# Value products of a head in two bursts instead of three, and softmax sums inverted batch by batch in eighths

### Which function is being tuned?

```python
scores = einsum('bhqd,bhkd->bhqk', qh, kh) / sqrt(HD)          # B=8, H=12, S=1056, HD=8
scores = scores * causal + -10000.0 * (1.0 - causal)
weights = softmax(scores, axis=-1)
ctx = einsum('bhqk,bhkd->bhqd', weights, vh)
out = ctx.transpose(0, 2, 1, 3).reshape(b, s, DC) @ W_back @ W_proj + b_proj
h = h + out                                                      # then h + ffn(layernorm(h))
```

### What was edited?

The seven products of keys 8 to 2 form one burst of 2912 columns after chunk 7; keys 1 and 0 stay after chunk 2 of the next head. The sums of each batch are read back by eight DMAs into 96 partitions of 144 columns, inverted by one reciprocal, stored to DRAM by eight DMAs, and loaded again beside the context of that batch, as 12 partitions of 1152 columns. Seven of the eight batches are inverted inside the head loop, the last one in the last stage.

```diff
--- before.py
+++ after.py
-AV_AFTER = {5: (8, 7, 6, 5, 4), 8: (3, 2)}
+AV_AFTER = {7: (8, 7, 6, 5, 4, 3, 2)}
 BEHIND_AFTER = {2: (1, 0)}
...
+EIGHTHS = 2 * QT
+EIGHTH = SQ // EIGHTHS
+SUMS_AT, INVERSE_AT, STORE_AT = 3, 5, 8
...
+    r_dram = nc.dram_tensor("inverse_sums", (B, H, SQ), F32, kind="Internal").ap()
...
-        sums = sb("sums", [HEADS, QT, QW])
-        rsums = sb("rsums", [HEADS, SQ])
-        spread = sb("spread", [HEADS, B, CR])
+        sums = sb("sums", [EIGHTHS * H, EIGHTH])
+        rsums = sb("rsums", [EIGHTHS * H, EIGHTH])
+        inverse = sb("inverse", [H, RING2, SQ])
+        spread = sb("spread", [H, CR])
...
-            def load_sums(lo, hi, loaded):
-                sp.dma_start(sums[lo:hi], c_dram[lo:hi].rearrange("h (c r) t -> h r c t", c=QT)[:, HD]).then_inc(loaded, 16)
+            def load_sums(b):
+                for k in range(RING3):
+                    sp.wait_ge(av_stored[k], 16 * ((b + 1) * H // RING3))
+                for e in range(EIGHTHS):
+                    c, at = e // 2, e % 2 * EIGHTH
+                    sp.dma_start(sums[e * H:e * H + H], c_dram[b * H:b * H + H, 32 * c + HD, at:at + EIGHTH]
+                                 ).then_inc(sums_loaded, 16)
+
+            def store_inverse(b):
+                sp.wait_ge(rsums_ready, b + 1)
+                for e in range(EIGHTHS):
+                    sp.dma_start(r_dram[b, :, e * EIGHTH:e * EIGHTH + EIGHTH], rsums[e * H:e * H + H]).then_inc(rsums_stored, 16)

             def load_context(b):
+                sp.wait_ge(rsums_stored, 16 * EIGHTHS * (b + 1))
+                sp.dma_start(inverse[:, b % RING2], r_dram[b]).then_inc(cx_loaded[b % RING2], 16)
...
-                    load_sums(0, CONTEXT_READY, sums_loaded)
...
+                if b and hh == SUMS_AT:
+                    load_sums(b - 1)
+                if b and hh == STORE_AT:
+                    store_inverse(b - 1)
                 if seq + LEAD - 1 < HEADS:
                     rows_to_queries(seq + LEAD - 1)
             context_out(HEADS - 1)
...
-            load_sums(CONTEXT_READY, HEADS, last_sums_loaded)
+            load_sums(B - 1)
             def stores_and_loads(i):
+                if i == 1:
+                    store_inverse(B - 1)
...
+            def inverse_sums(b):
+                dve.wait_ge(sums_loaded, 16 * EIGHTHS * (b + 1))
+                if b:
+                    dve.wait_ge(rsums_stored, 16 * EIGHTHS * b)
+                nc.vector.reciprocal(rsums[:], sums[:]).then_inc(rsums_ready, 1)
...
                     if which == 0 and u:
                         best_of_blocks(u - 1)
+                    if which == 0 and u >= H and u % H == INVERSE_AT + LEAD:
+                        inverse_sums(u // H - 1)
...
-            def inverse_sums(heads):
-                nc.vector.reciprocal(rsums[0:heads], sums[0:heads].rearrange("p c t -> p (c t)")).then_inc(rsums_ready, 1)
...
+                if i == 1:
+                    inverse_sums(B - 1)
...
-                    if (b, c) == (B - 1, 0):
-                        dve.wait_ge(last_sums_loaded, 16)
-                        dve.wait_ge(spread_done, b * QT)
-                        inverse_sums(HEADS)
                     normalise(b, c)
...
-            dve.wait_ge(sums_loaded, 16)
-            inverse_sums(CONTEXT_READY)
             dve.wait_ge(wsum_done, 1)
...
             def spread_sums(b, c):
-                heads = CONTEXT_READY if b < B - 1 else HEADS
-                pe.wait_ge(rsums_ready, 1 if b < B - 1 else 2)
+                pe.wait_ge(cx_loaded[b % RING2], 16 * (QT + 1) * (b // RING2 + 1))
...
-                mm(spreadP, spread[0:heads, b], rsums[0:heads, c * QW:c * QW + QW], start=True, stop=True
+                mm(spreadP, spread[:], inverse[:, b % RING2, c * QW:c * QW + QW], start=True, stop=True
                    ).then_inc(spread_done, 1)
```

More of the change, by code:

```diff
@@ L178 @@
 TAIL = HEADS - LEAD
-CONTEXT_READY = TAIL - TAIL % H
 def stores_of(b):
@@ L373, in early_fusion_kernel @@
         hB_loaded = [sem(f"hB_loaded{i}") for i in range(H_RING)]
-        sums_loaded, last_sums_loaded, rsums_ready = sem("sums_loaded"), sem("last_sums_loaded"), sem("rsums_ready")
+        sums_loaded, rsums_ready, rsums_stored = sem("sums_loaded"), sem("rsums_ready"), sem("rsums_stored")
         spread_done, cxn_ready = sem("spread_done"), sem("cxn_ready")
@@ L477, in _ @@
                 sp.dma_start(cxn[CR:CR + 1, k, S:SQ], row_of_ones[:, 0:SQ - S]).then_inc(late_loaded, 16)
-            sp.dma_start(spread[:], spread_rows.rearrange("b r c -> r b c")).then_inc(late_loaded, 16)
+            sp.dma_start(spread[:], spread_rows[0, 0:H]).then_inc(late_loaded, 16)
             sp.dma_start(w1f[:], w1).then_inc(late_loaded, 16)
@@ L573, in first_loads_of_c @@
                 if hh == H_RING + 1:
-                    for k in range(RING3):
-                        sp.wait_ge(av_stored[k], 16 * (CONTEXT_READY // RING3))
-                    load_sums(0, CONTEXT_READY, sums_loaded)
                     for b in range(RING2):
@@ L625, in _ @@
             context_out(HEADS - 1)
-            for k in range(RING3):
-                sp.wait_ge(av_stored[k], 16 * (HEADS // RING3))
-            load_sums(CONTEXT_READY, HEADS, last_sums_loaded)
+            load_sums(B - 1)
             def stores_and_loads(i):
+                if i == 1:
+                    store_inverse(B - 1)
                 if is_group(i):
@@ L1094, in normalise @@
                 if c == 0:
-                    dve.wait_ge(cx_loaded[k], 16 * QT * (b // RING2 + 1))
+                    dve.wait_ge(cx_loaded[k], 16 * (QT + 1) * (b // RING2 + 1))
                     if b >= RING2:
```

### Where does the old version spend its time?

How to read it: one execution, slowest core, us unless ns; L and a number is a source line. 1 busy time by engine, 2 the same in 40 slices (tenths; PEclk the granted TensorE clock), 3 DMA queues, 4 the chain that set the end, 5 groups by cost and what they waited for, 6 DMA issues and landing times.

```text
span 1208.1 us, 39265 instructions
## 1 busy us (share of the span) xinstructions
PE 1089.0 (90%) x15183; PEld 735.7 (61%) x15183; DVE 981.8 (81%) x2266; ACT 800.4 (66%) x1595; POOL 282.8 (23%) x901
## 2 busy tenths in 40 slices
PE   6869999989999999999999999999988777775775
PEld 5658888865666666665665666656644555554554
DVE  2435555559999999999999999999975999999995
ACT  0312112122888888888888888888855878875884
POOL 6001000011122122222212212221210343442451
PEclk9979999986999999999999999999988899998998
DMA  9367777741422404224132141331400122220101
GB/s 283 82 159 198 208 219 211 226 127 29 87 58 47 95 24 76 67 45 84 37 76 70 34 91 42 65 78 43 130 15 13 46 70 66 73 63 20 56 31 30
DMA packets 84718, 104.94 MB, mean 87 GB/s; under 512 B 18200, under 2 KB 72633, under 8 KB 82587
## 3 DMA queue, kind: packets, MB, share of 16 engines
q1 hardware_dynamic: 84450, 102.39, 33.2%
q0 software_dynamic: 96, 0.20, 0.0%
HBM read 64.03 MB, written 37.81 MB: 84 GB/s over the span
## 4 chain that ended last, share of the span: by engine, by line
PE 60%; DVE 26%; issue 7%; DMA 2%; SPq 2%; ACT 1%; POOL 1%; DVEq 0%; ACTq 0%; POOLq 0%
PE psum L1488 19%; PE psum L1459 11%; PE psum L1294 9%; DVE blocks L1067 8%; PE psum L1326 4%; PE psum L1420 4%; PE psum L1465 3%; DVE shared L1160 3%; DVE shared L1181 2%; PE psum L1332 2%; PE psum L1397 2%; DVE blocks L1061 2%; DVE shared L1188 1%; DVE bnC L1124 1%; DVE rsums L1087 1%
## 5 line engine op out<-in xcount | busy, mean ns | idle before, releaser
L921 ACT ACTIVATE shared<-psum 128x512 f32<-128x512 f32 x960 | 503.7, 578 | 71.8 <-PE psum L1459 35.8
L1067 DVE TENSOR_REDUCE blocks<-psum 128x4 f32<-128x512 f32 (+1 forms) x768 | 426.2, 615 | 0.0
L1459 PE MATMUL psum<-qs,ks 51*128 51x512 bf16 (+7 forms) x1728 | 325.4, 279 | 0.1
L1488 PE MATMUL psum<-shared,vs 128*9 128x160 f32 (+8 forms) x6144 | 284.2, 295 | 0.0
L1420 PE MATMUL psum<-ks,qs 51*128 51x512 bf16 (+1 forms) x960 | 227.7, 321 | 2.7
L1465 PE MATMUL psum<-below,halves 64*128 64x64 bf16 (+3 forms) x1920 | 206.6, 195 | 0.0
L1459 PEld LDWEIGHTS psum<-qs,ks 51*128 51x128 bf16 x1728 | 134.4, 94 | 111.9 <-ACT shared L921 73.0
L1488 PEld LDWEIGHTS psum<-shared,vs 128*9 128x9 f32 x6144 | 131.0, 90 | 56.3 <-issue 26.1
L1465 PEld LDWEIGHTS psum<-below,halves 64*128 64x128 bf16 x1920 | 150.3, 94 | 24.5 <-issue 0.7
L1061 DVE TENSOR_REDUCE blocks<-psum 128x4 f32<-128x512 f32 x192 | 132.9, 692 | 38.4 <-PE psum L1403 38.3
L1294 PE MATMUL psum<-shared 128*128 128x192 f32 x768 | 136.5, 337 | 23.1 <-DMA shared<-in_xT 19.7
(11 more groups left out here) (156 smaller groups left out, 1685.5 us busy)
## 6 DMA issues: line engine op xcount, KB each, us to landing
shared<-in_xT SPq DMA_DIRECT2D x15, 1536.0 KB, 8.6
context<-av SPq DMA_DIRECT2D x96, 118.1 KB, 1.9
qs<-q_parts SPq DMA_DIRECT2D x96, 99.0 KB
ks<-k_parts SPq DMA_DIRECT2D x96, 99.0 KB
embedded<-shared SPq DMA_DIRECT2D x16, 384.0 KB, 9.2
shared<-embedded SPq DMA_DIRECT2D x8, 768.0 KB, 5.0
q_parts<-shared SPq DMA_DIRECT2D x16, 288.0 KB, 2.7
k_parts<-shared SPq DMA_DIRECT2D x16, 288.0 KB, 3.7
```

Source lines behind the costliest of these rows:

```text
L921: nc.scalar.activation(w32[:, n * BANK:n * BANK + CHUNK_W[n]], s2P[(seq * NS2 + n) % RING3][:, 0:CHUNK_W[n]], ACT.Exp).then_inc(exp_done, 1)
L1067: nc.vector.tensor_reduce(blocks[:, x, at:at + many], by_block[:, 0:many], AX_X, ALU.max, negate=True).then_inc(s1_read, 1)
L1459: last = mm(place[:, at:at + w], kk[:, keys], q[:, P * j + a:P * j + a + w], start=True, stop=True, skip_group_check=True)
L1488: last = mm(place, value, mine, start=j == (NT if c == 0 else NT - 1), stop=True, skip_group_check=True)
```

### How long did it take before?

| | |
|---|---|
| time, median of 3 runs | 1213.82 us (1212.22 to 1216.53) |
| the profiled execution's own time | 1209.95 us |
| its span in the trace | 1208.1 us |
| PE (TensorE matmul) busy | 1089.0 us, 90% |
| DVE (VectorE) busy | 981.8 us, 81% |
| ACT (ScalarE) busy | 800.4 us, 66% |
| chain that ended last | PE 60%, DVE 26%, issue 7%, DMA 2%, SPq 2% |
| value products, line 1488 | 6144 matmuls, 284.2 us busy |

### What happened to the run time?

Run time went up by 4.2%.

The changed kernel takes 1265.28 us (median of 4 runs, 1262.90 to 1269.55), against 1213.02 us before in the same series: a ratio of 1.0416, 95% interval 1.0378 to 1.0454. It is slower by 52 us, where 15 us less had been forecast.

What follows compares the result with a forecast made beforehand. The prediction took TensorE to bound the head loop, with VectorE close behind. From 1213.8 us it took 12 for the merged burst and 7 for the reciprocals, and added 4 for DMAs: 1199 us, range 1184 to 1214 us.

Steps and rivals of the forecast that it cites:

- TensorE bounds the loop, with VectorE close behind it: Head loop, 300 to 880 us: TensorE busy 99.5 of 100 us, VectorE 93.9, ScalarE 88.3; one head every 6.1 us.
- A burst carries about 0.27 us beyond its columns, which a merged one saves: TensorE's value bursts: 1984 and 1472 columns took 1.08 and 0.87 us; one burst fewer could return 0.27 us a head.
- One burst fewer gives 0.12 us a head, 12 us in all, held down only by VectorE's idle time: Head loop: estimated minus 12 us over 96 heads, with VectorE's idle time capping the gain at about 0.37 us a head.
- The slower way: the long burst drains ScalarE's stock, 0.2 us a head: Head loop: 2912-column burst, about 1.55 us, empties three score banks; TensorE waits, 19 us lost, near 1230 us; slower, chance 0.15.
- The two reciprocals of 7.3 us are repaid by eight of 0.92 us: VectorE's inversions: minus 14.6 us for two large, plus 7.4 us for eight small, net minus 7 us.
- Nine more small DMAs behind the last head cost 4 us: SyncE's queue after the last head: eight small loads and one more of the inverses, plus 4 us.

### Why was the prediction wrong?

The main cause of the 52 us: in the new order TensorE makes five chunks of scores with no value product between them (chunks 3 to 7 of a head's ten), and the ring between it and ScalarE has three PSUM banks. The first three chunks of that run find a free bank. The last two, chunks 6 and 7, wait for the exponentials of the chunk three places back and start 0.06 us after they end. Against a run with a fourth bank these two waits are 0.25 and 0.34 us, and a head takes 6.71 us instead of 6.11. The schedule alone, put into the kernel before, cost 61 us (1274.6 against 1213.5).

What shows it: with ScalarE's and VectorE's work cut to half, the kernel before kept its 6.11 us a head, but the new order still took 6.44, as the three banks held TensorE up even then. With a fourth bank for the scores added to that, and row reductions cut further so that their three banks held nobody up, it took 6.13. The sum behind it is short. With four banks TensorE goes from the start of chunk 4 to that of chunk 7 in 0.83 us. Chunk 4 occupies its bank for 1.37 us, from its own start to the end of its exponentials, and for 1.16 us with half the work. With three banks chunk 7 needs that same bank: 1.37 + 0.06 - 0.83 = 0.60 us, as much as a head lost.

Why the old order didn't suffer: its bursts stood three to four chunks apart, and each burst gave ScalarE time to empty the banks for the chunks behind it, so that every chunk of an ordinary head started at least 0.31 us after its bank was free. A burst is the time in which the consumers catch up, as well as work.

Point by point:

- *TensorE bounds the loop, with VectorE close behind it.* Right for TensorE: halving ScalarE's work left the kernel before at 1213.9 us, and an ordinary head stayed at 6.11 us even with VectorE's halved as well. VectorE counts only in every fourth head, with text scores (7.31 to 6.90 us); the kernel went to 1198.8 us.
- *A burst carries about 0.27 us beyond its columns, which a merged one saves.* Wrong. From its first matmul to the next matmul of another kind, the merged burst took 1.63 us, the two that it replaces 0.92 and 0.71 us. Nothing is saved. The 0.27 us was an intercept drawn through two durations that are spans to the end of the last matmul; the next matmuls begin before that.
- *One burst fewer gives 0.12 us a head, 12 us in all, held down only by VectorE's idle time.* This is the step that failed, and its sign with it: the head became 0.60 us longer, the loop of the schedule alone 55.8 us. The 0.12 us was taken from the 0.27 us that isn't there. The prediction named the shared rings, and asked only how much a shorter TensorE could gain. It put the wait of TensorE for a bank at nothing: it didn't set the time that a chunk holds its bank (1.37 us for chunk 4) against the time in which TensorE makes three chunks without a burst (0.83 us).
- *The slower way: the long burst drains ScalarE's stock, 0.2 us a head.* The symptom came true: ScalarE was dry 1.05 us, VectorE 0.60 us behind each long burst. As the mechanism it falls short. With the burst cut in two around a chunk, in pieces of the old lengths, the kernel still took 1257.7 us, and chunks 6 and 7 of the run ahead of it waited as before. With four banks the burst was as long as ever, and an ordinary head was back within 0.02 us of the old one. So the one path by which the prediction saw the change become slower had the direction, but TensorE waits ahead of the burst and not behind it, and the price was a third of the measured 0.60 us.
- *The two reciprocals of 7.3 us are repaid by eight of 0.92 us.* Right in the first half: what lies behind the loop became 14.3 us shorter with the inversion in eighths alone. A small reciprocal takes 1.04 us, not 0.92, and two large ones less one small are 13.6 us of the 14.3. The seven inside the loop are 7.3 us, and six of the heads that hold them grew by 0.90 to 0.95 us. But the loop grew by 16.1 us, so this part of the change is worth nothing (1214.2 us, ratio 0.997 to 1.004). 6.7 us more are waits of TensorE ahead of the first chunk of a head, in five of the seven batches, each where that head's row maxima were loaded directly behind the eight small reads of the sums. The prediction put the DMAs inside the loop at nothing. That they are the cause is likely, but no run isolates it.
- *Nine more small DMAs behind the last head cost 4 us.* Eight small reads took 3.13 us of SyncE's queue, about 0.4 us each, as estimated. But the stretch behind the loop shows no such cost: it became shorter by 14.3 us, where 13.6 less 4 would be 9.6. The cost wasn't measured by itself.

The Trainium skill, page "PSUM — Partial Sum Buffer", section "Specifications (TRN2)", gives eight banks of 512 float32 a partition. The kernel's rings agree with it: 4 for row scores, 3 for scores, 1 for the value products. The fourth score bank could be had only by taking one from VectorE's ring.

What stays open: four score banks with whole exponentials and whole reductions were not tried. At full load the mechanism rests on the trace (chunks 6 and 7 start 0.06 us after their bank is free) and on the halved exponentials, which took 22 us off by ending nearly all of chunk 6's wait; the fourth bank was tested at reduced work only. Not shown either is whether the long idle spell of the consumers adds anything of its own at full load. The run with four banks also lost its filler matmuls and most of its reductions, so its 1211.8 us isn't the time of a usable kernel; the 6.13 us head is what it shows.

### What carries over to other kernels?

Before moving other work out from between the leading engine's hand-overs, look at the longest run of hand-overs that is left, and at what the ring lets it do. Take how long one hand-over holds its buffer, from its own start to the end of the consumer's work on it. Set that against the time in which the leading engine, unhindered, comes back to the same buffer. Where the first is longer, the leader waits for the difference, although it was never held up before. The count alone doesn't tell: a run of four and a second run of five, behind the long burst, cost nearly nothing here. Work that stands between hand-overs is slack for the consumers, so a merged burst must save more than the slack that it takes away, and it may save nothing. Take the cost of a burst from its first start to the next instruction's start, and not from a line through two durations.

### What did the runs show of the hardware?

- Merging two bursts of float32 matmuls that stood between bf16 matmuls saved nothing: 1.63 us merged, 0.92 + 0.71 us apart, at the granted clock 1.00.
- A float32 reciprocal of VectorE took 7.33 us for 1152 columns and 1.04 us for 144: 6.2 ns a column and about 0.14 us fixed. A row reduction of 512 columns took 0.615 us, 1.2 ns a column. The Trainium skill, page "VectorE: DVE Perf Modes", section "First, the fixed hardware budget", describes the reciprocal as an iterative division with a repeat count of 8; the trace agrees that it is several times slower a column, here 5 times and not 8.
- The granted clock fell to 0.50, which is 1.2 GHz, behind waits of TensorE. Where it had waited 5.2 us for the first large reciprocal, the mean clock was 0.61 (893 to 908 us of the kernel before). Behind a wait of 2.65 us inside the loop of the kernel with the inversion in eighths alone, it was 0.50 (804 to 807 us). The changed kernel has no such wait in the first 20 us behind its loop, and its clock stayed at 1.00 there (960 to 975 us). In the run with four banks, which left out the filler matmuls, it was 0.50 for 15 us (905 to 920 us).
- The clock doesn't explain the gain behind the loop: its mean over that whole stretch is 0.93 in the kernel before (322.2 us) and 0.93 with the inversion in eighths alone (307.9 us).
